# Key sums, coefficients and Gram blocks of a pair of tiles moved to later slots in steps 3 and 7 of a chunked delta-rule layer

### What is the reference?

```python
x = x + attn(layernorm(x))
# attn:
q = l2norm(silu(conv(x @ Wq)));  k = l2norm(silu(conv(x @ Wk)));  v = silu(conv(x @ Wv))
beta = sigmoid(x @ Wb)
def step(S, inp):                       # scanned over the tokens
    q_, k_, v_, b_ = inp
    u = b_[..., None] * (v_ - einsum('bhk,bhkv->bhv', k_, S))
    S = S + einsum('bhk,bhv->bhkv', k_, u)
    o = einsum('bhk,bhkv->bhv', q_, S)
    return (S, o)
o = o * rsqrt(mean(o * o) + RMS_EPS) * norm_w
return o @ Wo
# then
x = x + (top-4-of-16 experts + shared expert)(layernorm(x))
```

### What was edited?

`late_gram(u)` is true for u = 3 and u = 7 alone. In these steps, DVE takes `k_sums` of both tiles of the pair and `coefs` in slot 4 instead of slots 1 and 2, and POOL its `k_lengths` in slot 4 instead of 2. The first Gram block of the pair is multiplied by PE in slot 4 (before: slot 2) and scaled by DVE in slot 5 (before: slot 3). The second one is multiplied in slot 2 and scaled in slot 3 of the next step (before: slots 4 and 5 of the same step). Its stores and loads of lanes move along, and the waits of `gram` and `scores` are fitted to the new order. No instruction is added or removed.

```diff
--- before.py
+++ after.py
@@ -318,6 +318,10 @@
     INVERT = 21
     ROUTE_AT, ROUTE_PARTS = (NT - TPG + 2, 2), 5 + 2 * (NG - 1)
 
+    def late_gram(u):
+
+        return u % 4 == 3 and 0 < u < NT - 8
+
     def tile_ok(t):
         return 0 <= t < NT
 
@@ -472,13 +476,17 @@
                             v = u - 2
                             sp.wait_ge(s_x2, v + 1)
                             sp.dma_start(av[v], x2r[v % 2][:, :]).then_inc(s_x2s[v % 2], 16)
-                    if s == 4 and not even and u > -3 and tile_ok(u + 5):
+                    if s == 4 and not even and u > -3 and tile_ok(u + 5) and not late_gram(u):
                         store_gram(u + 5)
-                    if s == 5 and not even and u > -3 and tile_ok(u + 6):
+                    if s == 5 and not even and u > -3 and tile_ok(u + 6) and not late_gram(u):
                         load_lanes(u + 5)
                         store_gram(u + 6)
-                    if s == 0 and even and u >= 0 and tile_ok(u + 5):
+                    if s == 0 and even and u >= 0 and tile_ok(u + 5) and not late_gram(u - 1):
                         load_lanes(u + 5)
+                    if late_gram(u - 1) and s in (0, 4):
+                        store_gram(u + 4 + s // 4)
+                    if late_gram(u - 1) and s in (2, 5):
+                        load_lanes(u + 4 + s // 4)
                     if opening(u, s) in (11, 13):
                         store_gram((opening(u, s) - 11) // 2)
                     if opening(u, s) in (12, 14):
@@ -661,7 +669,7 @@
                         q_coefs(0)
                     if s == 0 and not even and pair_ok((u + 5) // 2) and u != -3:
                         beta_halves((u + 5) // 2)
-                    if s == 2 and not even and pair_ok((u + 5) // 2) and u != -3:
+                    if s == (4 if late_gram(u) else 2) and not even and pair_ok((u + 5) // 2) and u != -3:
                         k_lengths((u + 5) // 2)
                     if s == 2 and even and pair_ok((u + 6) // 2) and u + 6 > 2:
                         halo((u + 6) // 2, 2)
@@ -957,7 +965,7 @@
             def gram(t, u):
                 p = t // 2
                 least(pe, s_N, t)
-                if t % 2 == 0:
+                if t % 2 == 0 or late_gram(u - 1):
                     least(pe, s_PT, capped(u + 2))
                 for n in range(HH):
                     for c in range(2):
@@ -968,7 +976,7 @@
 
             def scores(t):
                 p = t // 2
-                least(pe, s_N, capped(t + 5 if t % 2 else t + 4))
+                least(pe, s_N, capped(t + 5 if t % 2 and not late_gram(t - 2) else t + 4))
                 for n in range(HH):
                     for c in range(2):
                         for f in range(2):
@@ -1205,8 +1213,10 @@
                             qT(2 * old)
                         if even and old == PAIRS - 1:
                             vT_turn(2 * old)
-                        if not even and pair_ok(pq) and pq >= 2:
+                        if not even and pair_ok(pq) and pq >= 2 and not late_gram(u):
                             gram(2 * pq, u)
+                        if late_gram(u - 1):
+                            gram(u + 5, u)
                     if s == 3:
                         if tile_ok(u - 1):
                             oT_turn(u - 1)
@@ -1226,7 +1236,7 @@
                         if not even and pair_ok(new) and new != 1:
                             xT(2 * new + 1)
                         if not even and pair_ok(pq) and pq >= 2:
-                            gram(2 * pq + 1, u)
+                            gram(2 * pq + (not late_gram(u)), u)
                     if s == 5:
                         if tile_ok(u + 1):
                             merge_w(u + 1)
@@ -1570,19 +1580,27 @@
                         make_v(opening(u, s) - 14)
                     if opening(u, s) in (19, 20):
                         q_sums(opening(u, s) - 19)
+                    if s == 3 and late_gram(u - 1):
+                        scale_gram(u + 5)
                     if s == 1 and tile_ok(u - 1):
                         o_sums(u - 1)
                     if even and pair_ok(pk) and s in (2, 4):
                         conv(g0 + s - 2)
                     if not even and pair_ok(pq):
-                        if s in (1, 2) and pq != 1:
+                        if s in (1, 2) and pq != 1 and not late_gram(u):
                             k_sums(2 * pq + s - 1)
                             if s == 2:
                                 coefs(pq)
+                        if s == 4 and late_gram(u):
+                            k_sums(2 * pq)
+                            k_sums(2 * pq + 1)
+                            coefs(pq)
                         if s == 4 and pq == 0:
                             scale_gram(0)
-                        if s in (3, 5) and pq > 1:
+                        if s in (3, 5) and pq > 1 and not late_gram(u):
                             scale_gram(2 * pq + s // 4)
+                        if s == 5 and late_gram(u):
+                            scale_gram(2 * pq)
                         if s in (0, 2, 4):
                             conv(g0 + 4 + s)
                     if s == 1 and tile_ok(u - 3):
```

### Where does the old version spend its time?

The page is one execution under the profiler, slowest core; times in us unless marked ns, Lnnn a source line. Parts: engine busy times, 40 slices in busy tenths (PEclk is TensorE's granted clock), DMA queues, the critical chain, the costliest instruction groups (busy, mean ns, idle before and its releaser), DMA issues.

```text
span 1369.8 us, 27279 instructions
## 1 busy us (share of the span) xinstructions
PE 1313.6 (96%) x8490; PEld 830.5 (61%) x8491; DVE 871.5 (64%) x2430; ACT 366.0 (27%) x782; POOL 337.7 (25%) x396
## 2 busy tenths in 40 slices
PE   8978999999998999979999999999999999999996
PEld 7857777887776565534444455555555555555553
DVE  4896688549656723826111277777777777777774
ACT  4635554555453233211000011111111111111111
POOL 1201213232221321302564012222222222212221
PEclk9999999999999999989999999999999999999997
DMA  5205542733366397377547646667666656564420
GB/s 156 55 9 109 87 114 72 140 87 88 81 136 165 93 205 161 108 161 249 190 179 245 193 66 131 132 133 177 147 137 132 132 131 128 128 140 69 77 50 1
DMA packets 208512, 171.04 MB, mean 125 GB/s; under 512 B 71472, under 2 KB 160560, under 8 KB 208432
## 3 DMA queue, kind: packets, MB, share of 16 engines
q1 hardware_dynamic: 135056, 114.16, 32.1%
q0 software_dynamic: 16496, 34.23, 12.7%
q10 hardware_dynamic: 56880, 21.54, 7.5%
HBM read 91.06 MB, written 82.73 MB: 127 GB/s over the span
## 4 chain that ended last, share of the span: by engine, by line
PE 53%; DVE 2%; issue 0%; POOLq 0%; DVEq 0%; ACT 0%
PE pD L2107 15%; PE pG L2087 13%; PE pU L2096 13%; PE pG L2051 3%; PE pU L2051 3%; PE pD L2070 3%; DVE ups L1998 1%; PE pU L2045 1%; PE pD L2065 0%; POOLq L1825 0%; DVE w L1724 0%; DVE w L1725 0%; DVE route_keep L1723 0%; DVE qf L1736 0%; DVE q L1743 0%
## 5 line engine op out<-in xcount | busy, mean ns | idle before, releaser
L1998 DVE STREAM_TRANSPOSE ups<-a 32x96 f32<-32x96 f32 (+1 forms) x1264 | 330.2, 261 | 43.0
L1895 POOL DMA_INDIRECT out<-y,ix x79 | 123.0, 1557 | 483.2 <-ACT y L1951 325.0
L2107 PE MATMUL pD<-w,ups 128*128 (+1 forms) x474 | 219.4, 599 | 3.6 <-DVE ups L1998 3.6
L2087 PE MATMUL pG<-w,xsT 128*128 x632 | 199.9, 459 | 0.0
L2096 PE MATMUL pU<-w,xsT 128*128 x632 | 199.9, 460 | 0.0
L2087 PEld LDWEIGHTS pG<-w,xsT 128*128 128x128 f32 x632 | 119.8, 190 | 88.1 <-issue 37.5
L2096 PEld LDWEIGHTS pU<-w,xsT 128*128 128x128 f32 x632 | 120.4, 191 | 66.5
L913 PE MATMUL pProj<-front_region 128*128 128x256 f32 x624 | 157.0, 396 | 1.8 <-ACT front_region L689 1.4
L2107 PEld LDWEIGHTS pD<-w,ups 128*128 128x128 f32 (+1 forms) x474 | 91.1, 193 | 97.7 <-issue 81.5
L1272 DVE SCALAR_TENSOR_TENSOR front_region<-front_region,cw 128x256 f32<-128x256 f32 x288 | 131.7, 499 | 15.2 <-ACT front_region L705 11.8
L913 PEld LDWEIGHTS pProj<-front_region 128*128 128x128 f32 x624 | 114.7, 193 | 20.5 <-ACT front_region L705 2.3
(11 more groups left out here) (237 smaller groups left out, 1595.3 us busy)
## 6 DMA issues: line engine op xcount, KB each, us to landing
w<-in_up_T SPq DMA_DIRECT2D x16, 1408.0 KB
slot_rows<-zeros SPq DMA_DIRECT2D x79, 266.0 KB
xs<-slot_rows ACTq DMA_DIRECT2D x316, 64.0 KB
w<-in_down_T SPq DMA_DIRECT2D x16, 512.0 KB
front_region<-in_L_attn_hidden_states SPq DMA_DIRECT2D x16, 256.0 KB, 3.0
x2r<-in_L_attn_hidden_states SPq DMA_DIRECT2D x16, 256.0 KB, 4.8
partial_sums<-x2r SPq DMA_DIRECT2D x16, 256.0 KB, 3.5
x_normed<-x2n SPq DMA_DIRECT2D x16, 256.0 KB, 2.1
```

Source lines behind the costliest of these rows:

```text
L1895: pool.indirect_dma_start(out=flat, out_offset=bass.IndirectOffsetOnAxis(ap=ix[1 - par][:, 0:1], axis=0), in_=y[1 - par][:, :], in_offset= ...
L1998: dve.transpose(aT[par][B * to:B * to + B, 0:n, rows], a[rows, 0:len(IC) * P].rearrange("p (c n) -> p c n", c=len(IC))[:, 0:n, B * to:B * ...
L2087: mm = pe.matmul(pG[0][:, 0:I], xsT[par][:, k, :], w[:, bass.ds(slot, 1), 2 * I * k:2 * I * k + I], start=(k == 0), stop=(k == DC - 1))
L2107: mm = pe.matmul(pYq[:, :], aT[1 - par][0:m, c, :], down[0:m, :, UPW + D * c:UPW + D * (c + 1)], start=(c == 0), stop=(c == 2))
```

### What were the times without the change?

| what | value |
|---|---|
| time, median of 3 (lowest to highest) | 1371.7 us (1370.51 to 1374.91) |
| profiled execution, its own time / its span | 1371.58 us / 1369.8 us |
| PE busy | 1313.6 us (96%) |
| DVE busy | 871.5 us (64%) |
| ACT busy / POOL busy | 366.0 us (27%) / 337.7 us (25%) |
| `Rs` instructions (two for each of 16 tiles) | first at 117.6 us, last at 565.8 us |

### Did it help?

Run time stayed within half a per cent, down by 0.32%.

| what | before | after |
|---|---|---|
| median of 20 runs each, run in turns (lowest to highest) | 1370.23 us (1365.09 to 1376.68) | 1367.12 us (1361.44 to 1371.49) |
| ratio, with its 95% interval | | 0.9968 (0.9956 to 0.9979) |
| span of the profiled execution | 1369.8 us | 1362.9 us |
| PE busy / DVE busy | 1313.6 / 871.5 us | 1306.6 / 871.2 us |
| last `Rs`, start | 565.79 us | 561.25 us |

The ratio puts the gain at 0.32%, or 4.4 us of 1370.2 us, with an interval of 2.9 to 6.0 us; the two medians as they stand lie 3.1 us apart. The two profiles differ by 6.9 us in span, but by only 4.7 us from the first `Rs` (117.61 and 117.79 us) to the last one. The rest of the 6.9 us comes behind the attention, where the change touches nothing.

The account below looks back on a forecast made before the run. The prediction took DVE's queue ahead of the residual to bound steps 3 and 7, and TensorE the rest. Waits (4.0 us) and clock (4.1 us), together 8.1 us less some tenths, gave 1364 us, between 1359 and 1369.5 us.

Parts of the forecast that it names:

- What bounds the two steps: Steps 3 and 7: DVE's queue ahead of the second chunk's residual bounds them; TensorE waits 2.6 and 3.4 us for it.
- How much the wait shrinks: Steps 3 and 7: 2.0 us of DVE work leaves each; waits become 0.6 and 1.4 us, 4.0 us gained.
- No new wait for TensorE: Moved work lands in slot four, with 3.0 us of idle DVE time before slot five's scaling; TensorE gets no new wait.
- The clock: Lower clock behind the waits: step 3 gets its 3.3 us back, step 7 half of its 1.5 us, 4.1 us in all.
- The sum: Steps 3 and 7: 4.0 us from the waits and 4.1 us from the clock, together 8.1 us.
- passing on to the end: Rest of the program: TensorE sets it, so the 8.1 us should reach the end but for some tenths.

### Why was the prediction right, and which of its steps missed?

The change made the kernel faster by 0.32% (ratio 0.9968, 0.9956 to 0.9979), about 4.4 us. The time of 1367.1 us lies in the stated range of 1359 to 1369.5 us, 3.1 us above the stated 1364 us. Luck had a part in that: the forecast started from 1371.7 us, the median of three runs, and its gain of 7.7 us, taken from the 1370.2 us of twenty runs, would have given 1362.5 us. Nor do the runs settle whether the gain is over 0.3%, as the interval runs from 0.21% to 0.44%.

The main cause: in steps 3 and 7 of the attention's pipeline TensorE waits for the residual of the second chunk, and DVE, which works without a gap there, reaches that residual 2.0 us sooner once the key sums and coefficients no longer stand ahead of it. The waits went from 2.6 and 3.4 us to 1.1 and 1.9 us. Only part of this comes through, because a second chain, the inverse of four tiles on its way through DRAM, ends right behind it. With the sums put behind the residual but ahead of the inverse's last part, the residual was just as early and the inverse 2.0 us later, and no gain was left that the runs can show: 0.9995 (0.9977 to 1.0014). In the profile of that kernel the wait for the inverse was 3.8 us in step 3, 1.7 us of it from a store that landed late, and 0.7 us in step 7.

**What bounds the two steps (predicted: DVE's queue ahead of the residual).** Right. The residual started at 220.11 instead of 221.93 us in step 3, in a profile that lay 0.18 us later until then.

**How much the wait shrinks (predicted: by the 2.0 us of DVE work, to 0.6 and 1.4 us).** Mis-sized by a quarter. The waits were 1.1 and 1.9 us, 1.5 us less. The change also takes one Gram block off TensorE ahead of the wait, about 0.5 us of matmuls, so TensorE arrives 0.5 us sooner and has to do that work later, when nobody else is late. With the block multiplied in its old slot, the waits were 0.6 and 1.4 us, the predicted ones.

**No new wait for TensorE (predicted).** This is the step that failed. The first merge with the inverse (`merge_w`, end of steps 3 and 7) now waited 1.5 and 0.3 us for a DMA in one profile, 0.8 and 0 us in another. The kernel before had shown no wait there, but its slack could have been read. These are the end of the inverse, the issue of the last load and the merge in step 3 of the kernel before:

```profile
225.76 0.38 DVE L1482 COPY route_keep<-route_keep 128x256 f32<-128x256 f32 x1
...
231.09 0.45 SPq L414 DMA_DIRECT2D TT<-inverse_turned  x1
...
235.41 0.69 PE L985 MATMUL pT<-TT,NP 32*32 32x32 f32 x32
```

The inverse ended at 226.14 us, and the last load, issued at 231.09 us and landing after about 2.0 us as these loads do in the median, was there at about 233.1 us. TensorE came to the merge at 235.41 us. So the slack was about 2.3 us in step 3, and by the same reading about 0.9 us in step 7 (last load issued at 358.57 us, merge at 361.47 us). The inverse came 2.4 us sooner by the change, but TensorE came to the merge 4.9 us sooner (at 230.55 us), by the earlier residual and the full clock, which is 0.2 us more than the slack allowed. Most of the wait of 1.5 us has another source: store, loads and their landing took 8.3 us in step 3 (from 223.73 to 232.02 us), and 7.1 us in step 7 (from 349.66 to 356.75 us), as loads were issued more slowly in step 3. Where tiles 4 and 8 were given an inverse that lay ready in DRAM, the waits were gone and the two pairs of steps were 1.5 and 0.35 us shorter. With the Gram block alone in its old slot, TensorE came to the merge 0.5 us sooner behind the residual and waited 0.6 and 0.9 us there, though no load was issued slowly: what is gained at the residual meets this second chain. With the ready inverse and the Gram block in its old slot, the waits alone gave 3.8 us, which is near the predicted 4.0; in the change as made they gave 1.0 and 2.1 us in its two profiles.

The way through DRAM is two stores of 128 KB and, once both have landed, six loads that SyncE issues one behind the other. In step 3 of the changed kernel the stores landed 2.0 and 2.2 us after their issues, and the loads of `TT` after 1.9 us in the median. The Trainium skill, "DMA: Bandwidth & Descriptors", section "Anatomy of one DMA — SWDGE (gpsimd) path", gives about 2.0 us of fixed cost for one DMA, mostly the receipt of the write; that section is on another path of issue, and the landings measured here agree with its size. The issues fill the rest:

```profile
223.76 0.33 SPq L405 DMA_DIRECT2D inverse_turned<-route_keep  x1
224.13 0.42 SPq L406 DMA_DIRECT2D inverse_rows<-route_keep  x1
226.36 0.32 SPq L418 DMA_DIRECT2D TT<-inverse_turned  x1
226.72 0.45 SPq L421 DMA_DIRECT2D NP<-inverse_rows  x1
227.21 2.33 SPq L418 DMA_DIRECT2D TT<-inverse_turned  x2
229.58 0.45 SPq L421 DMA_DIRECT2D NP<-inverse_rows  x1
230.08 0.45 SPq L418 DMA_DIRECT2D TT<-inverse_turned  x1
```

This is the timeline of SyncE's queue in step 3 of the changed kernel: 2.2 us from the second store's issue at 224.13 us to the first load's, which waits for its landing, and 4.2 us from the first load's issue to the end of the last one. One pair of loads took 2.33 us to issue (0.94 us for the same pair in step 7). These 1.4 us are nearly the whole wait of 1.5 us, and more than the difference to the 0.3 us of step 7. In the second profile of the changed kernel the pair took 1.76 us in step 3 and 0.94 us in step 7, which is the whole of its wait of 0.8 us. In both profiles of the kernel before it took 0.94 to 0.95 us in both steps. Why it was slow in step 3 of the changed kernel, and whether the change brings that about, stays open.

**The clock (predicted: 4.1 us back, all of step 3 and half of step 7).** Right in its way, too large in its size, as far as two profiles of each kernel can say. Steps 3, 4, 7 and 8 had three stretches at half clock (1.7 us each) in both profiles of the kernel before, and one and two in those of the changed kernel: 1.5 fewer on average, 2.6 us. In these steps, over the eight profiles of all kernels tried, the clock fell during or within about 2 us of every wait of 2.6 us or more (5 of 5), behind 2 of 4 waits of 1.9 us, and behind none of 8 waits for the residual of 0.6 to 1.4 us. Over the whole attention (100 to 590 us) the same profiles have 17 waits of TensorE of 2.6 us or more, and a fall during each or within about 2 us behind it. They also have falls at 4 of 13 waits of 1.2 to 1.7 us, and none at 56 waits of 0.6 to 1.2 us. So a wait of 1.4 us, to which the prediction gave half of the loss, is not free of risk either. What the prediction left out is that the clock also falls in steps 4 and 8 with TensorE busy throughout, in 9 of 16 cases, in a place of small matmuls (32x32 ones, and some of 8 columns) that the change doesn't touch. It fell there with no wait for the inverse at all, and once in the kernel before, so neither that wait nor the new order is needed for it. Near 300 us, in step 6, it fell in 7 of the 8 profiles, those of the kernel before among them, without a wait of 0.6 us or more. Whether the new order makes the falls in steps 4 and 8 more frequent isn't shown: they came in 1 of 4 cases in the kernel before and in 8 of 12 in the kernels with the new order. Here the profiles vary for one and the same kernel. The Trainium skill, "TensorE: Matmul & The Clock Gate", section "What's actually happening" of part 1, says that the hardware's activity window runs freely and that the same kernel is therefore measured with a different number of slow matmuls at its start. Here the falls in the middle of the kernel differ likewise between the two profiles of each kernel.

**The sum.** Predicted 8.1 us; the two profiles of each kernel give 4.1 us on average over these steps (97.25 us before, 93.1 us after), of it about 1.5 us by waits and 2.6 us by the clock, and the timing gives 4.4 us. From the first residual to the last the two profiles took 449.3 us on average before and 444.2 us after, and lost 11.7 and 8.9 us by the clock, which gives 5.1 us, 2.8 of it by the clock. The timing fits with the gain in the attention passing on to the end, as predicted. Single profiles can't show it: the spans differ by 6.9 us in the first pair of profiles and by 12.3 us in the second. Open remains how many slow stretches each kernel has on average, as that rests on two profiles each; the split between waits and clock is as uncertain.

### What carries over to other kernels?

Before a late piece of work is made earlier, look for the chain that ends next at the same consumer or just behind it: take the time from the end of its producer to the first use, subtract what its transfers take in the trace, and cap the gain by that slack and by what the change itself moves that chain forward (here 2.3 and 2.4 us in step 3). Count in that a transfer or its issue can come late in single cases. Work that moves from in front of a wait to behind it is not free, even on the engine that waits: a wait hides it, and outside the wait it counts in full. And where a wait is followed by lower clock, removing most of it can give back more than the wait itself, but by whole stretches and not in every execution, so count it by its chance and from more than one profile.

### What did the runs show of the hardware that was not expected?

- In the attention of the eight profiles the granted clock fell to half at all 17 waits of TensorE of 2.6 us or more, at 3 of 5 waits of 1.9 to 2.1 us, at 4 of 13 waits of 1.2 to 1.7 us and at none of 56 waits of 0.6 to 1.2 us. It also fell with TensorE busy without a gap for 12 us before, in a stretch of 32x32 matmuls and matmuls of 8 columns (0.52 from 243 to 246 us in the kernel whose tiles 4 and 8 took an inverse that lay ready in DRAM).
- The same code had different falls in different executions: three further ones at 154 to 186 us, the first behind a stop of TensorE of 2.1 us without a releaser in the profile, in the kernel with the ready inverse, which is the same as the changed one up to there, and 3.4 us lost between 340 and 368 us in one profile of the changed kernel where the other had lost none.
- A load of the inverse took SyncE 0.45 us to issue in the median and up to 1.8 us in single cases of the changed kernel (up to 1.5 us in the kernel before), on a chain that TensorE waited for. A store of 128 KB on that chain landed after 3.9 us once, and after 2.2 us as a rule.
